# Unread products of constant tables ahead of four waits of TensorE in a two-layer GIN and mixture-of-experts kernel

## The chip, the cores and the metric

One NeuronCore of a Trainium2 chip runs the whole kernel. The metric is the device time of one execution in microseconds (us), compared as the median of several executions. Engines are named as the profile names them: PE is TensorE (PEld its weight loads, which run beside the products), DVE is VectorE, ACT is ScalarE, POOL is GpSimd, SP is SyncE, which here only issues DMAs.

## The reference, cut to what matters

```python
def gin(x, src, dst, W1, b1, gamma, beta, W2, b2):
    agg = segment_sum(x[src], dst, 6250)
    h = relu(batchnorm((x + agg) @ W1 + b1, gamma, beta))
    return relu(h @ W2 + b2)
h = batchnorm(layernorm(x), g0, b0)          # 6250 nodes x 256
h = relu(gin(h, src, dst, W1a, b1a, g1, bt1, W1b, b1b))
x = x + relu(gin(h, src, dst, W2a, b2a, g2, bt2, W2b, b2b))
x = x + ffn(layernorm(x))    # shared gelu FFN + top 2 of 8 experts
```

There are 106250 directed edges, self loops among them. The batch norms need the mean and variance over all 6250 nodes before any node can go on: that is where the engines run dry. The change touches only the stretches around these statistics.

## The kernel before, in words

The nodes are 50 tiles of 125; most loops go over 25 chunks of two tiles. Each engine has its own program written out in order, and semaphores are the only link between them: `wait_ge(semaphore, value)` holds the engine that meets it, and with it everything behind it in that engine's program.

1. **Front.** ACT normalises rows, PE transposes them (`turn`, L1131), ACT copies them back (`keep_turned0`, L867), DVE gathers the batch norm's statistics (L1558) and aggregates them (L1582). Then PE's `first_product` (L1179) multiplies each chunk, staged by ACT (`stage_h0`, L891, two calls a chunk), by W1a; ACT copies the result (`keep_h0`, L896) and DVE makes the low part (L1602). Eight products make a chunk. Two buffers alternate. Between chunks, from chunk 10 on, PE turns edge keys (L1158, L1159) and, from chunk 13 on, multiplies one-hot matrices (`build_pair`, L1169) into a table of edge counts, tile by tile; ACT copies them out (`keep_counts`, L928). POOL prepares the keys meanwhile (L716 to L729), and DVE sums the valid ones (L1515).
2. **Aggregation, layer 0.** Thirty of the fifty tiles are summed as dense count matrices times all features: `apply` (L1233), 50 products a tile, one a step. The counts of a tile are laid out as float by ACT and DVE in five blocks (`lay_counts`, L964 and L1671). The other twenty go by gathered rows (`add_slot`, L1246; the gathers are POOL's, L757). In the first 13 steps PE also builds a pair of count windows a step, for tile 1, with some for tile 2; three PSUM banks hold such pairs until ACT has kept them.
3. **Transition, layer 0.** After the last sum is transposed (`turn_sum`, L1260), DVE aggregates the statistics (L1582), ACT takes the root (L882), DVE makes scale and shift (L1585 to L1588), ACT applies them with relu (`relu_norm`, L1010), and PE goes through `inner_product` (L1284) and `next_product` (L1293) with DVE's `keep_inner` (L1743) between. The values come back from DRAM by SP's DMAs (`z_tiles`, L611).
4. **Aggregation, layer 1**, with counts loaded back from DRAM, and no building.
5. **Transition, layer 1.** The same chain, then `last_product` (L1302), DVE's `take_y` (L1759, L1764), which adds the original rows of x, loaded again by SP (L615), row statistics, and row normalisation.
6. **The FFN**: shared part (L1347, L1362) and experts (L1402, L1416), the last 980 us or so.

PE's program has, ahead of the four places that the change touches: the last `turn` and then the wait for `feat0` (first product); a wait for `const_ready`, the branch over a fallback that is not taken, and an increment of `applied`, which lets ACT and DVE lay the first counts (aggregation, once a layer); and the end of the step loop, once a layer, followed by the wait for the weights. PSUM bank 6 is first used after the first product has begun (edge keys, count windows); bank 7 holds sums of odd dense tiles, the last of which has been read when the last `turn_sum` of a dense tile runs. The tables `IOTAL` (128x128 fp16 with a stride of two elements) and `IOTAK` (128 x 500 fp16) are constants of the front, laid down by DVE at the start; `IOTAL` lies in the `gnn` arena.

Of the kernel before, what the change touches and what calls it, by code (L numbers as in the profile page):

```python
# [36 lines left out]
KEYS = TILES * WIN  # L37
# [45 lines left out]
def slots_due(g):  # L83

    return min(SLOT_TILES * SLOTS, max(0, (g - LAG) * SLOT_TILES * SLOTS // (STEPS - LAG - TAIL)))


def slot_tiles(g):
    return slots_due(g) // SLOTS


def pairs_due(g):


    return min(DENSE * PAIRS, PAIRS + min(PAIRS, g) + PAIRS * g // TILES)
# [59 lines left out]
def build(nc, x, src, dst, srcf, dstf, vecs, w1a, w1b, w2a, w2b, rows, wr, w1s, w2s, b1, w1p, w2p, b2p, out):  # L155
# [10 lines left out]
    with ExitStack() as ctx:  # L166
        def sb(name, shape, dt=F32):
            return ctx.enter_context(nc.sbuf_tensor(name, shape, dt))
# [61 lines left out]
        def gnn_as(name, shape, dt, words):  # L230
            return nc.alloc_sbuf_tensor_at(name, [128, *shape], dt, offset=E_AT + 4 * room(words=words))
# [22 lines left out]
        IOTAL = gnn_as("iota_low", (128, 2), F16, 128)  # L254
# [98 lines left out]
        IOTAK = sb("IOTAK", [128, KEYS, 2], F16)  # L353
# [32 lines left out]
        PS = ctx.enter_context(nc.psum_tensor("PS", [128, 8, 512], F32))  # L386
# [63 lines left out]
        def wait_count(eng, semaphore, value):  # L450

            if isinstance(value, int) and value <= 0:
                return
            eng.wait_ge(semaphore, value)
# [26 lines left out]
        def any_edges(eng):  # L481

            start = eng.value_load(ANYI[0:1, 0:1], min_val=0, max_val=GROUPS)
            stop = eng.value_load(ANYI[0:1, 1:2], min_val=0, max_val=GROUPS)
            return start, stop
# [635 lines left out]
        def _(pe):  # L1121
# [16 lines left out]
            for c in range(SIDES):  # L1138
                for j in range(8):
                    t = nc.tensor.matmul(below_psum[:, c, :], BELOW[0:LAST_ROWS, j, c, :], ONES16[0:LAST_ROWS, :],  # L1140
                                         start=j == 0, stop=j == 7)
# [21 lines left out]
            def build_pair(pair):  # L1163
                quad = QUADS * (pair // PAIRS) + pair % PAIRS // 2
                pe.wait_ge(windows_hot, 2 * quad + 2)
                wait_count(pe, counts_kept, pair - COUNT_BANKS + 1)
                first = 2 * (pair % PAIRS) % QUAD
                for w in range(min(2, WINDOWS - 2 * (pair % PAIRS))):
                    t = nc.tensor.matmul(count_psum[pair % COUNT_BANKS][:, w * KEYS:(w + 1) * KEYS],  # L1169
                                         LO_[:, quad % QUADS_AHEAD, first // 2, :, w], MV_[:, quad % QUADS_AHEAD, first // 2, :, w],  # L1170
                                         start=True, stop=True)
                t.then_inc(built, 1)

            def first_product(c, p):
# [5 lines left out]
                                             W1A[:, k, :], start=k == 0, stop=k == KD - 1)  # L1180
                t.then_inc(h0_made, 1)

            pe.wait_ge(feat0, CHUNKS)
            pe.wait_ge(gnnw_in, 16)
            for c in range(CHUNKS):
# [5 lines left out]
                if c == KEYS_AT + KEY_BANKS:  # L1191
                    pe.wait_ge(good_ready, 1)
                    start, stop = any_edges(pe)
# [4 lines left out]
            for layer in range(2):  # L1198
# [20 lines left out]
                    pe.wait_ge(any_done, GROUPS * TILES * (layer + 1) + 1)  # L1219

                pe.sem_inc(applied, 1)

                def apply(i, h, layer=layer, rows_ready=rows_ready):
                    n = DENSE * layer + i
                    if i == 0 and h % 2 == 0:
                        pe.wait_ge(rows_ready, h // 2 + 1)
                    if h == 0:
                        wait_count(pe, sum_ready[0], n - 1)
                    if h % BH == 0 and h // BH in ACT_BLOCKS[layer]:
                        pe.wait_ge(laid_act, act_laid(layer, i) + ACT_BLOCKS[layer].index(h // BH) + 1)  # L1230
                    elif h % BH == 0:
                        pe.wait_ge(laid_dve, dve_laid(layer, i) + DVE_BLOCKS[layer].index(h // BH) + 1)
                    t = nc.tensor.matmul(sum_psum[0][i % 2], A32[0:NODE, h, :], H2[0:NODE, h, :],  # L1233
                                         start=h == 0, stop=h == TILES - 1)
                    if h % BH == BH - 1:
                        t.then_inc(applied, 1)

                def add_slot(s, layer=layer):
                    j, k = divmod(s, SLOTS)
                    q, n = s // PER, SLOT_TILES * SLOTS * layer + s  # L1240
                    if s % PER == 0:
                        pe.wait_ge(gathered[layer][q % RING], 16 * PER * (q // RING + 1))
                    if k == 0:
                        wait_count(pe, sum_ready[1], SLOT_TILES * layer + j - 1)
                    pe.wait_ge(hot_ready, n + 1)
                    nc.tensor.matmul(sum_psum[1][j % 2], HOT[:, n % HOTS, 0:NODE], GATHERED[:, q % RING, s % PER, :],  # L1246
                                     start=k == 0, stop=False).then_inc(slot_used, 1)
                    if k == SLOTS - 1:
                        nc.tensor.matmul(sum_psum[1][j % 2], IDENTR[0:NODE, 0:NODE], H2[0:NODE, DENSE + j, :],
                                         start=False, stop=True).then_inc(summed_slots, 1)  # L1250
# [3 lines left out]
                def turn_sum(side, turns=turns):  # L1254
                    pe.wait_ge(sum_ready[side], turns[side] + 1)
                    for s in range(2):
                        wait_count(pe, z_kept[s], KD * turns[s])
                    turns[side] += 1
                    for k in range(KD):
                        t = nc.tensor.transpose(z_psum[side][:, k, :], SUM[side][:, k * 128:(k + 1) * 128],  # L1260
                                                IDENT[0:NODE, 0:NODE])
                    t.then_inc(sum_turned[side], 1)

                for g in range(STEPS + AFTER):
                    i, h = divmod(g, TILES)
                    if i < DENSE:
                        apply(i, h)
                    if layer == 0:
                        for pair in range(pairs_due(g), pairs_due(g + 1)):
                            build_pair(pair)  # L1270
                    for s in range(slots_due(g), slots_due(g + 1)):
                        add_slot(s)
                    if h == 6 and i > 0:
                        turn_sum(0)
                    for n in range(slot_tiles(g - 6), slot_tiles(g - 5)):
                        turn_sum(1)


                def inner_product(c, p):
# [735 lines left out]
```

## Time and profile before

| what | us |
|---|---|
| median of 3 executions | 2323.51 |
| lowest, highest | 2319.72, 2325.26 |
| the profiled execution, its own time | 2319.23 |
| its span, first to last instruction | 2317.5 |

The profile is of one execution. Its times are counted from the first instruction; 1.73 us of the execution lie outside the span. Busy time of PE is the time in which at least one product is in flight, as modelled from the records. PEclk is the clock that the throttle granted TensorE, as a share of 2.4 GHz: 0.50 is 1.2 GHz. The record of it begins with the first change that the profiler saw.

### The profile page before, as it was taken

The page shows a single profiled execution, that of the slowest core. Times are in us where ns is not written, and L with a number is a line of the kernel's source. Part 1 is how long each engine was busy: PE and PEld are TensorE (multiplying, and loading weights), DVE is VectorE, ACT ScalarE, POOL GpSimd, SP SyncE. Part 2 cuts the span into 40 slices and gives each one's busy share as a digit, 9 for nine tenths or more (in the row PEclk, how much of TensorE's full clock was granted, in tenths as well). Part 3 has the DMA queues.
Part 4 walks back from the last instruction along what each step waited for, and adds up shares of the span by engine and source line. Part 5 has one row for each costly group of instructions (what it writes and reads, how often), then busy time and mean ns, then how long its engine had stood idle before and what let it go on. Part 6 is the DMA issues. An engine that isn't in the chain of part 4 may idle for free.

```text
span 2317.5 us, 40013 instructions
## 1 busy us (share of the span) xinstructions
PE 2181.6 (94%) x13620; PEld 1862.6 (80%) x13621; DVE 1250.8 (54%) x3089; ACT 1228.3 (53%) x2176; POOL 1150.5 (50%) x1037
## 2 busy tenths in 40 slices
PE   3799999999989999999997989999999999999997
PEld 2566666666668777777776879999999999999997
DVE  8687776777734333333334875554455544455443
ACT  5676666666634444444443754545544554455443
POOL 4547777777730477777771348870022332233222
PEclk9999999999999999999999989999999999999998
DMA  6478888888885788888887523320223333233222
GB/s 146 142 243 261 266 266 265 269 257 264 267 272 177 220 280 278 270 273 279 277 265 217 119 64 103 107 70 18 72 51 83 78 81 79 46 78 82 44 44 37
DMA packets 188529, 388.89 MB, mean 168 GB/s; under 512 B 31023, under 2 KB 114785, under 8 KB 187530
## 3 DMA queue, kind: packets, MB, share of 16 engines
q0 software_dynamic: 86560, 219.08, 34.7%
q1 hardware_dynamic: 75507, 137.24, 19.0%
q10 hardware_dynamic: 26359, 31.26, 4.2%
q8 instruction: 56, 0.92, 0.2%
q14 instruction: 47, 0.39, 0.1%
HBM read 275.98 MB, written 111.41 MB: 167 GB/s over the span
## 4 chain that ended last, share of the span: by engine, by line
PE 67%; POOL 4%; DVE 4%; DMA 4%; issue 3%; ACT 1%; DVEq 0%; ACTq 0%; SPq 0%; POOLq 0%
PE PS L1233 18%; PE PS L1416 13%; PE PS L1402 11%; PE PS L1347 5%; PE PS L1246 5%; PE PS L1362 5%; POOL gathered_parts L757 4%; DMA gathered_parts<-table,gnn 3%; PE PS L1169 2%; PE PS L1284 2%; PE PS L1293 2%; PE PS L1302 1%; PE PS L1322 1%; PE PS L1385 1%; DVE shared_gelu_parts L1888 1%
## 5 line engine op out<-in xcount | busy, mean ns | idle before, releaser
L757 POOL DMA_INDIRECT gathered_parts<-table,gnn x720 | 729.4, 1013 | 409.7 <-issue 182.6
L1233 PE MATMUL PS<-parts,counts 125*125 125x512 f32 x3000 | 903.1, 406 | 6.8 <-ACT counts L964 6.8
L1233 PEld LDWEIGHTS PS<-parts,counts 125*125 125x125 f32 x3000 | 544.1, 187 | 118.3 <-issue 5.1
L1682 DVE TENSOR_SCALAR slot_hot<-gnn 128x125 fp32r<-128x125 f32 x720 | 219.8, 307 | 383.7 <-PE PS L1246 382.2
L834 POOL DMA_INDIRECT out<-H,TOKEN x104 | 182.9, 1758 | 454.3 <-DVE TOKEN L1950 421.4
L1085 ACT ACTIVATE FT<-PS,B 128x256 f32<-128x256 f32 x416 | 174.4, 473 | 300.3 <-PE PS L1402 292.2
L928 ACT CAST staged_counts<-PS 128x500 uint8<-128x500 f32 (+1 forms) x390 | 240.8, 625 | 161.3 <-PE PS L1169 158.6
L1416 PE MATMUL PS<-weight,slot_gelu_parts 128*128 128x256 f32 x2496 | 311.8, 284 | 7.6 <-DVE slot_gelu_parts L1932 7.6
L1416 PEld LDWEIGHTS PS<-weight,slot_gelu_parts 128*128 128x128 f32 x2496 | 302.1, 190 | 9.5 <-DVE slot_gelu_parts L1932 9.5
L1402 PE MATMUL PS<-slot_feat_parts,weight 128*128 128x256 f32 x2496 | 308.2, 283 | 0.5 <-issue 0.5
L1246 PE MATMUL PS<-gathered_parts,slot_hot 128*125 128x512 f32 x720 | 294.4, 409 | 11.3 <-DMA gathered_parts<-table,gnn 11.3
L1402 PEld LDWEIGHTS PS<-slot_feat_parts,weight 128*128 128x128 f32 x2496 | 303.0, 190 | 1.1 <-issue 1.1
L964 ACT CAST counts<-staged_counts 125x1250 fp32r<-125x1250 uint8 x165 | 203.6, 1236 | 108.1 <-PE PS L1233 102.5
L1932 DVE TENSOR_TENSOR slot_gelu_parts<-FT,slot_gelu_parts 128x512 fp32r<-128x512 f32 x208 | 139.3, 694 | 188.6 <-ACT slot_gelu_parts L1078 188.6
L1362 PE MATMUL PS<-shared_weight,shared_gelu_parts 128*125 128x256 f32 x1200 | 168.3, 292 | 19.3 <-DVE shared_gelu_parts L1888 14.2
L1362 PEld LDWEIGHTS PS<-shared_weight,shared_gelu_parts 128*125 128x125 f32 x1200 | 152.2, 192 | 33.1 <-DVE shared_gelu_parts L1888 27.3
L1246 PEld LDWEIGHTS PS<-gathered_parts,slot_hot 128*125 128x125 f32 x720 | 133.8, 186 | 43.5 <-DMA gathered_parts<-table,gnn 17.9
L1063 ACT ACTIVATE H<-PS,B 128x250 f32<-128x250 f32 x200 | 83.0, 468 | 154.2 <-PE PS L1347 150.7
L1169 PE MATMUL PS<-window_hot,low_hot 128*128 128x250 f16 x750 | 153.0, 282 | 2.4 <-DVE window_hot L1614 2.1
L1347 PE MATMUL PS<-shared_feat_parts,shared_weight 128*128 128x250 f32 x1200 | 144.6, 279 | 0.5 <-DVE TMP L1861 0.5
L964 ACT CAST counts<-restaged_counts 125x1250 fp32r<-125x1250 uint8 x75 | 92.4, 1237 | 95.7 <-PE PS L1233 95.2
L1347 PEld LDWEIGHTS PS<-shared_feat_parts,shared_weight 128*128 128x128 f32 x1200 | 142.0, 189 | 0.9 <-issue 0.6
(238 smaller groups left out, 2430.1 us busy)
## 6 DMA issues: line engine op xcount, KB each, us to landing
kept_counts<-staged_counts SPq DMA_DIRECT2D x30, 781.2 KB, 5.4
table<-parts SPq DMA_DIRECT2D x50, 448.0 KB
slots<-gnn ACTq DMA_DIRECT2D x54, 265.0 KB, 5.3
H<-slots SPq DMA_DIRECT2D x51, 265.0 KB, 2.7
z<-gnn SPq DMA_DIRECT2D x100, 125.0 KB, 6.3
restaged_counts<-kept_counts SPq DMA_DIRECT2D x15, 781.2 KB, 6.6
staged_counts<-kept_counts SPq DMA_DIRECT2D x15, 781.2 KB, 6.6
gathered_parts<-table,gnn POOLq DMA_INDIRECT x720, 4.5
```

Of the source, the lines that this page charges most:

```text
L757: nc.gpsimd.indirect_dma_start(out=GATHERED[:, q % RING, s % PER, :].bitcast(F32), out_offset=None, in_=tables[layer], in_offset=bass.Indi ...
L834: nc.gpsimd.indirect_dma_start(out=out, out_offset=bass.IndirectOffsetOnAxis(ap=TOKEN[:, h:h + 1], axis=0), in_=SLOTOUT[:, h, :], in_offse ...
L928: nc.scalar.copy(STAGED[tile % 2][:, :, 2 * WIN * p:2 * WIN * p + wide * WIN].rearrange("q h (w d) -> q h w d", d=WIN), count_psum[pair % ...
L964: nc.scalar.copy(A32[0:NODE, BH * b:BH * b + BH, :], staged_counts(layer, tile)[0:NODE, BH * b:BH * b + BH, :]).then_inc(laid_act, 1)
L1169: t = nc.tensor.matmul(count_psum[pair % COUNT_BANKS][:, w * KEYS:(w + 1) * KEYS], LO_[:, quad % QUADS_AHEAD, first // 2, :, w], MV_[:, qu ...
L1233: t = nc.tensor.matmul(sum_psum[0][i % 2], A32[0:NODE, h, :], H2[0:NODE, h, :], start=h == 0, stop=h == TILES - 1)
L1246: nc.tensor.matmul(sum_psum[1][j % 2], HOT[:, n % HOTS, 0:NODE], GATHERED[:, q % RING, s % PER, :], start=k == 0, stop=False).then_inc(slo ...
L1347: t = nc.tensor.matmul(hidden_psum[f], W1S[wp][:, k, f * 128:(f + 1) * 128], SHARED_FEAT[:, xp, k, :], start=k == 0 and n == 0, stop=k == ...
L1362: t = nc.tensor.matmul(ffn_psum[:, ds(c % 2, 1), i, :], SHARED_GELU[:, xp, f, i * NODE:(i + 1) * NODE], W2S[wp][:, f:f + 1, :], start=f == ...
L1402: t = nc.tensor.matmul(slot_hidden_psum[f], W1X[q][wp][:, k, f * 128:(f + 1) * 128], SLOTFEAT[:, xp, k, :], start=k == 0 and n == 0, stop= ...
L1416: t = nc.tensor.matmul(slot_ffn_psum[:, h, :], SLOTGELU[:, xp, f, h * 128:(h + 1) * 128], W2X[q][wp][:, f, :], start=f == 0 and n == 0, st ...
L1682: v.tensor_scalar(HOT[:, n % HOTS, 0:NODE], IOTAN, DREL[:, s:s + 1], None, ALU.is_equal)\
```

## The change

PE's program gets 86 products in four blocks, none of which is read by anyone: 20 ahead of the first product (bank 6), 18 ahead of the first aggregation (bank 7, layer 0 only), and 24 at the end of each layer's aggregation (bank 7). Each loads `IOTAL` as the weights and streams the 500 columns of `IOTAK`. No wait and no semaphore is added, and no other engine's program is touched.

```diff
+            def keep_warm(bank, count):
+
+                for _ in range(count):
+                    nc.tensor.matmul(PS[:, bank, 0:2 * KEYS], IOTAL[:, :, 0], IOTAK[:, :, :].rearrange("p k o -> p (k o)"),
+                                     start=True, stop=True)
+
+            keep_warm(6, 20)
             pe.wait_ge(feat0, CHUNKS)
             pe.wait_ge(gnnw_in, 16)
             for c in range(CHUNKS):
...
                 pe.sem_inc(applied, 1)
+                if layer == 0:
+                    keep_warm(7, 18)
...
                     for n in range(slot_tiles(g - 6), slot_tiles(g - 5)):
                         turn_sum(1)
+                keep_warm(7, 24)
```

## Rows read from the trace of the kernel before

**Rows 1.** The page: busy time and share of each engine, and the clock line.

```profile
PE 2181.6 (94%) x13620; PEld 1862.6 (80%) x13621; DVE 1250.8 (54%) x3089; ACT 1228.3 (53%) x2176; POOL 1150.5 (50%) x1037
...
PEclk9999999999999999999999989999999999999998
```

**Rows 2.** PE's waits: who waited for whom, us in total, times, longest.

```profile
PE PS L1284 <- ACT gnn L1010: 6.5, 1, 6.5
```

**Rows 3.** Timeline (start, length, engine, line) of PE about the first product, then later.

```profile
67.56 1.10 PE L1131 MATMUL PS<-IDENT,STAGE 125*128 125x125 f32 x4 [0.36 <-ACT STAGE L862]
73.98 17.59 PE L1179 MATMUL PS<-gnn 128*125 128x256 f32 x64 [5.32 <-ACT gnn L891]
...
1268.22 0.59 PE L1131 MATMUL PS<-IDENT,STAGE 125*128 125x125 f32 x4
```

**Rows 4.** Timeline, 77 to 97 us: ACT's copy of chunk 1, POOL's last key step, DVE's key sum.

```profile
80.66 0.59 ACT L896 CAST parts<-PS 125x512 fp32r<-125x512 f32 x1 [1.33 <-PE PS L1179]
...
90.58 1.99 POOL L729 TENSOR_TENSOR H<-H 128x768 f32<-128x768 f32 x1
...
96.96 0.94 DVE L1515 TENSOR_REDUCE GOOD<-H 125x1 f32<-125x768 f32 x1
```

**Rows 5.** Timeline of PE, 137 to 143 us: first steps of the aggregation.

```profile
137.25 0.76 PE L1233 MATMUL PS<-parts,counts 125*125 125x512 f32 x1 [4.88 <-ACT counts L964]
...
138.98 0.77 PE L1233 MATMUL PS<-parts,counts 125*125 125x512 f32 x1
...
139.85 0.77 PE L1233 MATMUL PS<-parts,counts 125*125 125x512 f32 x1
...
142.20 0.47 PE L1233 MATMUL PS<-parts,counts 125*125 125x512 f32 x1
...
142.67 0.47 PE L1233 MATMUL PS<-parts,counts 125*125 125x512 f32 x1
```

**Rows 6.** Timeline of ACT, 139 to 148 us.

```profile
139.28 1.65 ACT L928 CAST staged_counts<-PS 128x500 uint8<-128x500 f32 x3
141.10 6.13 ACT L928 CAST staged_counts<-PS 128x500 uint8<-128x500 f32 x12 [0.16 <-PE PS L1169]
```

**Rows 7.** Timeline, 770 to 776 us: end of the layer 0 transition.

```profile
770.34 3.62 PE L1293 MATMUL PS<-gnn 128*125 128x256 f32 x16
...
775.85 12.26 PE L1233 MATMUL PS<-parts,counts 125*125 125x512 f32 x45 [1.90 <-ACT counts L964]
```

**Rows 8.** Timeline, 681 to 692 us: start of the layer 0 transition.

```profile
681.66 1.95 SPq L611 DMA_DIRECT2D z_tiles<-z  x4
...
685.72 6.20 PE L1284 MATMUL PS<-gnn 128*128 128x250 f32 x16 [6.46 <-ACT gnn L1010]
...
689.50 0.86 DVE L1743 TENSOR_SCALAR gnn<-PS,VEC 128x250 f32<-128x250 f32 x2 [5.05 <-PE PS L1284]
```

**Rows 9.** DMA view, 679 to 700 us: KB each, median us from issue to landing.

```profile
z_tiles<-z SPq DMA_DIRECT2D x1, 1000.0 KB, 4.7
```

**Rows 10.** Windows: length, busy us (count) of PE, PEld, DVE, ACT, POOL; PEclk, DMA share, GB/s.

```profile
132.00:137.00 5.00, 0.37 (x4) 0.09 (x1) 4.67 (x10) 2.06 (x3) 0.00 (x0) 0.76 0.90 256
...
680.00:681.00 1.00, 0.00 (x0) 0.00 (x0) 0.97 (x3) 0.00 (x0) 0.00 (x0) 0.85 0.21 73
...
690.00:691.00 1.00, 1.00 (x4) 0.82 (x3) 0.36 (x1) 0.58 (x2) 0.00 (x0) 0.53 0.98 420
...
1247.00:1248.00 1.00, 0.00 (x0) 0.00 (x0) 0.93 (x1) 0.04 (x1) 0.00 (x0) 0.66 0.45 41
1254.00:1255.00 1.00, 1.00 (x6) 0.88 (x5) 0.77 (x2) 0.84 (x2) 0.00 (x0) 0.93 1.10 270
```

**Rows 11.** Timeline, 1250 to 1264 us: layer 1 transition, PE, then DVE.

```profile
1250.31 9.04 PE L1302 MATMUL PS<-gnn 128*125 128x256 f32 x32 [6.46 <-ACT gnn L1010]
1262.98 5.41 PE L1302 MATMUL PS<-gnn 128*125 128x256 f32 x16 [3.63 <-ACT gnn L1010]
...
1258.92 0.69 DVE L1759 TENSOR_TENSOR TMP<-PS,ROWS 125x512 f32<-125x512 f32 x1 [1.05 <-DMA X<-in_x]
```

## The prediction

> **What bounds the kernel now.** I read the page first: PE is busy 94% of the span, and the clock line shows nearly full clock [rows 1]. So there is little to win from the clock as a whole; what can be won lies in short stretches after a wait. The list of PE's waits names the longest of them, 6.5 us for ACT's relu at the layer 0 transition [rows 2]; the brackets of the timeline give the same for all four places: 5.3 us ahead of the first product, 4.9 us ahead of the first aggregation, 6.5 us at each transition [rows 3, 5, 8, 11]. An end of PE's work before a wait is the start behind it less that idle time. The question for each is the same: in which state does TensorE's clock come out of the wait, how long does it stay there, and does the work behind it wait for PE or for someone else. For that I read the timeline around each wait and the granted clock in windows.
>
> The clock's price comes from equal work at both levels. A step of the aggregation with one product of 512 columns and two of 250 goes from start to start in 0.87 us at 0.50 (138.98 to 139.85) and 0.47 us at 1.00 (142.20 to 142.67) [rows 5]. That is 1012 columns, so one added product of 500 columns should take about 0.43 us low and 0.23 us high, an estimate from columns. Sixteen products of the dense kind take 6.20 us from a cold start [rows 8] and 3.62 us at full clock [rows 7]: 2.6 us between them.
>
> When does the clock rise? Work began at 137.25, 685.72 and 1250.31 [rows 5, 8, 11]. In a window the mean clock tells how much of it was at 1.00 and how much at 0.50, and this gives rises at 690.9 (clock 0.53 in 690 to 691) and 1254.1 (0.93) [rows 10], that is 5.2 and 3.8 us after the work began; at 137.25 the step's length has changed by 142.2, at most 5.0 us later [rows 5]. For the fall: 0.76 over 132 to 137 puts it at 134.6, 2.2 us after PE stopped at 132.4 [rows 5, 10]; 0.85 puts it at 680.7, 1.5 us after 679.25 [rows 8, 10]; 0.66 puts it at 1247.3, 3.5 us after 1243.84 [rows 10, 11]. So a gap of under a microsecond should not lower it.
>
> **The change part by part.** 86 products are added and nothing is taken away or made to wait. Each block runs while PE would stand still; it costs where it outlasts the wait and gains where the work behind it starts at full clock and someone waits for that work.
>
> *Ahead of the first product (20).* The transposes end at 68.66. Their groups of four take 1.10 us, the same form 0.59 us at 1268 [rows 3]: the clock is low here, whatever the page's clock line shows before its first record. The Trainium skill ("TensorE: Matmul & The Clock Gate", Part 4) says that transposes don't count as busy for the clock; this trace agrees, as they leave it low over some 50 us. The block starts at 68.7 low. With a rise after 4.8 us (between the 3.8 and 5.2 above and the nearly 6 that the first product seems to need, below), 11 products run at 0.43 and 9 at 0.23: 6.9 us, to 75.6, so it outlasts the wait, which ends at 73.98, by 1.6 us. Then 16 products take 3.6 us instead of 6.5 (73.98 to ACT's copy of chunk 1 at 80.66, less 0.2 for the handover [rows 3, 4]). Chunk 1 is copied at 79.4 instead of 80.66: **gain 1.3 us**. Bounds: a rise after 3.8 us gives 1.8; if the clock rises only once the 20 are out (8.6 us, to 77.3) it is a loss of 0.4. Does it carry? From 80 to 98 PE is the one waited for; POOL's keys end at 92.6 and DVE needs them at 96.96 [rows 4], so 4 us of slack stand against a shift of 1.3. After that keys, windows and counts follow each other on DVE, ACT and PE with nothing of fixed time, so I take it as carried in full.
>
> *Ahead of the first aggregation (18).* PE stops at 132.37. The branch before the block must be passed: at 775.85, in layer 1, PE is past the same branch at most 1.9 us after its last product [rows 7]. So the block starts between 132.4 and 134.3, and 18 x 0.23 = 4.2 us ends it between 136.6 and 138.5, against 137.25. The first steps then run at full clock: PE's own gain from 137.25 to about 141.4 would be some 2 us. But ACT is behind it: it lays counts until 139.28, then keeps pairs of windows, fifteen with only 0.16 us idle [rows 6], and PE can be just three pairs ahead. PE made faster waits for banks. **Gain 0.2 us**, by that idle time; bounds from 0.5 down to a loss of 0.5, if the block ends at 138.5 and the third pair comes late.
>
> *Transition of layer 0 (24).* PE is free at 679.25; 24 x 0.23 = 5.6 us ends at 684.9, 0.8 us ahead of the products at 685.72. The clock stays up over so short a gap. The first sixteen products save 2.6 us. Who is late next? DVE's copy of the first inner result takes 0.86 us and can start at 687.6 instead of waiting 1.9 us longer [rows 8]; it is done by 688.7, before PE wants it at 689.3. ACT's next relu needs z_tiles, whose transfers were issued from 681.66 on [rows 8]; one of 1 MB lands 4.7 us after its issue [rows 9], about 686.4. After this PE sets the pace, and the counts and gathers of layer 1 follow the last store. **Gain 2.6 us**, bounds 0 (held up by z_tiles) to 2.7.
>
> The products' own length matters here. By the Trainium skill (the same page, "Back-to-back issue gap") a stream of weight load and product with 512 columns sustains one per 131 ns; 24 of them would be done in 3.1 us, at 682.4, and leave a gap of 3.3 us. The steps of this trace say 0.23 us for one; the measurement decides. Should they be short after all, the clock could fall again before 685.72, as it did 1.5 us after PE stopped at 679.25: that is the third rival.
>
> *Transition of layer 1 (24).* The block runs from 1243.84 to 1249.4, ahead of 1250.31. PE saves up to 1.7 us, since it was low for 3.8 us and runs at little more than half speed there (3.8 x 0.45). But the work is not waited for: at 1258.92 DVE has stood 1.05 us for a DMA of X [rows 11]. Those transfers are issued by SP after the last sums, and no product of PE brings them forward. ACT's next relus, ahead of 1262.98, come behind DVE's statistics. **Gain 0**; bounds: 1.7 if the transfer were early, a loss of 1 if PE, now idle longer before 1262.98, finds the clock low for those 16 products (5.41 us against 3.62).
>
> Sum: 1.3 + 0.2 + 2.6 + 0 = 4.1 us. The profiled execution takes 2319.23, so 2315.1 for its like; it lies 4.3 us under the median of the runs shown, 2323.51, which becomes **2319.4**. That is 0.18%, just within the 0.2% (4.6 us) that a measurement of this kernel can tell from no change.
>
> **The rivals.**
>
> 1. *The gain of layer 1's transition carries too.* For it: PE is behind for 3.8 us here as elsewhere, and the transfer need not land at the same time in every execution. Against it: the DMA wait, 1.05 us long already [rows 11]. Sum 5.8 us: 2317.7, and faster by over 0.2%.
> 2. *The clock isn't lifted in time ahead of the first product.* The block is then 8.6 us, the first product late by 3.3 us but at full clock: a loss of 0.4 in place of 1.3. Sum 2.4 us: 2321.1. For it: a rise as late as 6 us after the first product began (its 16 products took 6.5 us, 2.9 over full clock, at 0.45 us lost for each us at the low one). Against: 4.8 us is more usual.
> 3. *Layer 0's transition gains nothing*: z_tiles late, or the products short and the clock down again. Sum 1.5 us: 2322.0.
> 4. *Slower: the products of constants do not do what they are there to do, as they neither raise nor hold the clock.* Then the first block ends at 77.3 with the first product as slow as before, +3.3. In the second the clock falls at 134.6 under way and it ends 1 us late, +0.5 behind ACT's slack. In the third, from 679.25, it falls at 680.7: 6 products at 0.23, 18 at 0.43 end at 688.4, +2.6 us, and the products stay low. The fourth ends 0.9 us late, within the DMA's 1.05. Together +6.4 us: 2329.9. It decides where the fall comes before a block's end. For it: nothing in the trace shows products of constants. Against it: fp16 products of one-hot tables stand among those that raised the clock between 137 and 142: two stand in each step of rows 5, between the products shown.
>
> **How the numbers follow.** Forecast 0.54; rival 1 0.12; rival 2 0.16; rival 3 0.11; rival 4 0.07. Which moment the rise comes at differs between executions (3.8 to 5.2 us here), worth about a microsecond at the first product and half at the transition, so the forecast itself spans 2317.5 to 2321.5 and passes 4.6 us in a third of its cases. Faster by over 0.2%: rival 1 and 0.20 of the forecast, with little else: 0.33. Slower: 0.06 from rival 4. Within 0.2%: 0.61. The range adds what the runs shown differ by about their median: from 2314.5 (rival 1 and a good run) to 2325.0, which leaves out rival 4 and the ends of the others.
>
> **What would show each step.** In the profile after: clock 1.00 in the windows before 137.25, 685.72 and 1250.31 of before, and an x64 group of L1179 some 2.5 us shorter than 17.59 that begins 1 to 2 us after ACT's second L891; ACT's fifteen copies at 139 to 147 as dense as before; L1284's first sixteen in 3.6 us and the time from the last L1260 to the first L1293 down by 2.6; at layer 1, DVE's wait for X grown from 1.05 to some 2.7 us. Wrong it would be if the DMA wait of layer 1 vanished, if added products took 0.13 or 0.43 us each throughout, or if L1293 still began 12.5 us after the last L1260.

## The result and the profile after

The change takes 2313.98 us at the median of 10 executions (2309.88 to 2318.22) against 2321.03 for the kernel before (10 executions, 2318.41 to 2326.94): ratio 0.9963, 95% interval 0.9953 to 0.9973. It is faster by 0.37%, 7.05 us by the medians, where 4.1 us and "within 0.2%" were forecast. Timed twice more with new executions of both kernels it came to 0.9977 (0.9967 to 0.9987) and 0.9973 (0.9963 to 0.9982), 6.2 and 7.3 us by the medians. The three intervals overlap from 0.9967 to 0.9973.

The profiled execution has a span of 2311.3 us against 2317.5. The page's clock line has lost its one 8 in the middle and kept only the last digit. That 8 is not one of the four places: it is the slice from 1332.6 to 1390.5 us, at the end of layer 1's transition and the start of the FFN, with a mean clock of 0.88 before and 0.91 after. A slice is 58 us long, too long to show a stretch of a few us, so the places are read from rows below.

```profile
PE 2191.4 (95%) x13706; PEld 1864.5 (81%) x13707; DVE 1249.3 (54%) x3089; ACT 1228.1 (53%) x2176; POOL 1153.4 (50%) x1037
...
PEclk9999999999999999999999999999999999999998
```

Behind it, PE's waits, to be read beside [rows 2] and the brackets of [rows 3, 5, 8, 11]. What is counted as waiting is shorter, as the added products fill it:

```profile
PE PS L1312 <- ACT gnn L1010: 7.8, 4, 3.9
PE PS L1242 <- ACT counts L964: 3.0, 2, 1.9
PE PS L1294 <- ACT gnn L1010: 1.4, 1, 1.4
PE PS L1179 <- ACT gnn L891: 1.3, 2, 1.0
```

The timeline of PE at the front, against [rows 3]. L1186 is the added product; lines behind it are moved down by 7 to 10.

```profile
67.67 1.10 PE L1131 MATMUL PS<-IDENT,STAGE 125*128 125x125 f32 x4 [0.36 <-ACT STAGE L862]
68.56 5.29 PE L1186 MATMUL PS<-IOTAK,iota_low 128*128 128x500 f16 x20
74.09 18.28 PE L1179 MATMUL PS<-gnn 128*125 128x256 f32 x80 [0.25 <-ACT gnn L891]
77.81 0.59 ACT L896 CAST parts<-PS 125x512 fp32r<-125x512 f32 x1 [0.16 <-PE PS L1179]
```

The block begins with the last transposes and is over after 5.3 us, ahead of the first product, which begins 0.1 us later than before and not 1.6. The last row is ACT's copy of chunk 1: it was at 80.66 [rows 4] and forecast for 79.4, and is now at 77.81, 2.9 us sooner. The low clock is the one thing the PEclk column can't show here, as its record begins with the first rise; that first record is at 70.38 us, 1.8 us into the block, where the kernel before has it at 79.96. The products say the same. Windows with the added products alone (PE busy us and count of products in flight):

```profile
68.60:70.40 1.80, 1.80 (x5) 0.72 (x5) 1.00 0.00 0
70.40:73.60 3.20, 3.20 (x17) 1.37 (x14) 1.00 0.00 0
```

The first five fill 1.8 us and seventeen (those at the edges counted twice) the next 3.2: 0.42 us from start to start, then 0.21.

At the aggregation the first step begins at 133.93, 3.3 us earlier than the 137.25 of [rows 5], and steps take 0.47 us from the first:

```profile
128.89 3.96 PE L1186 MATMUL PS<-IOTAK,iota_low 128*128 128x500 f16 x18
133.93 0.47 PE L1242 MATMUL PS<-parts,counts 125*125 125x512 f32 x1 [1.08 <-ACT counts L964]
...
136.73 0.90 PE L1169 MATMUL PS<-window_hot,low_hot 128*128 128x250 f16 x4 [0.91 <-ACT staged_counts L928]
```

The last row has the wait that took the place of the low clock: after three pairs PE has no free bank for 0.91 us, and ACT keeps the pairs one after another without a pause, against [rows 6]:

```profile
132.55 3.51 ACT L964 CAST counts<-staged_counts 125x1250 fp32r<-125x1250 uint8 x3 [2.63 <-DVE staged_counts L1687]
135.96 7.62 ACT L928 CAST staged_counts<-PS 128x500 uint8<-128x500 f32 x15
```

At the first transition the sixteen products take 3.62 us instead of 6.20, against [rows 8], and the clock is full from end to end (second fence: windows, PEclk third from the end):

```profile
675.56 5.23 PE L1186 MATMUL PS<-IOTAK,iota_low 128*128 128x500 f16 x24
682.19 3.62 PE L1294 MATMUL PS<-gnn 128*128 128x250 f32 x16 [1.40 <-ACT gnn L1010]
685.64 1.89 PE L1303 MATMUL PS<-gnn 128*125 128x256 f32 x8
```

```profile
675.00:681.00 6.00, 5.50 (x26) 2.52 (x26) 4.63 (x11) 0.96 (x4) 0.00 (x0) 1.00 0.43 139
681.00:686.00 5.00, 3.81 (x18) 3.46 (x19) 1.02 (x3) 3.10 (x6) 0.00 (x0) 1.00 1.02 435
1254.00:1255.00 1.00, 0.18 (x1) 0.19 (x2) 1.00 (x4) 1.00 (x3) 0.00 (x0) 0.90 1.10 264
1255.00:1258.00 3.00, 3.00 (x8) 2.33 (x9) 0.75 (x3) 1.83 (x4) 0.00 (x0) 0.50 1.11 275
```

The last two windows belong to layer 1's transition, where the gain is given back. Against [rows 11]:

```profile
1242.98 3.69 PE L1312 MATMUL PS<-gnn 128*125 128x256 f32 x16 [1.41 <-ACT gnn L1010]
1247.16 3.72 PE L1312 MATMUL PS<-gnn 128*125 128x256 f32 x16 [0.49 <-ACT gnn L1010]
1254.82 5.38 PE L1312 MATMUL PS<-gnn 128*125 128x256 f32 x16 [3.94 <-ACT gnn L1010]
```

```profile
1250.75 0.69 DVE L1769 TENSOR_TENSOR TMP<-PS,ROWS 125x512 f32<-125x512 f32 x1 [2.10 <-DMA X<-in_x]
...
1258.51 0.69 DVE L1769 TENSOR_TENSOR TMP<-PS,ROWS 125x512 f32<-125x512 f32 x1 [2.72 <-PE PS L1312]
```

DVE's wait for x has doubled to 2.10 us, PE comes back at 1254.82 into a low clock, takes 5.38 us for sixteen products, and DVE waits 2.72 us for it.

Leads of this profile over the one before, from the starts of the same instruction in both: 3.3 us at the first step of the aggregation, 3.6 at step 20, 6.1 at the first next product, 6.1 at layer 1's first step, 7.3 at its last transposed sum, 6.6 at the first shared product of the FFN, 6.2 at the end. The 1.2 us gained in layer 1's aggregation lie within that stage's scatter: it takes 466.0 to 468.1 us in all profiles of this study, with the change and without.

### The profile page after: what moved, and what is told of

Its sections match the earlier page's. It is cut to its first block, busy times and chain, and to the rows that moved or that the text cites. A ratio compares the mean times of both kernels' runs of the same rounds, so it can differ in the third digit from the quotient of the medians.

```text
span 2311.3 us, 40185 instructions
## 1 busy us (share of the span) xinstructions
PE 2191.4 (95%) x13706; PEld 1864.5 (81%) x13707; DVE 1249.3 (54%) x3089; ACT 1228.1 (53%) x2176; POOL 1153.4 (50%) x1037
## 4 chain that ended last, share of the span: by engine, by line
PE 67%; DVE 5%; DMA 4%; POOL 4%; issue 3%; ACT 1%; DVEq 0%; ACTq 0%; SPq 0%; POOLq 0%
PE PS L1242 18%; PE PS L1426 13%; PE PS L1412 11%; PE PS L1357 5%; PE PS L1255 5%; PE PS L1372 4%; POOL gathered_parts L757 4%; DMA gathered_parts<-table,gnn 3%; PE PS L1169 2%; PE PS L1303 2%; PE PS L1294 2%; PE PS L1312 1%; PE PS L1332 1%; PE PS L1395 1%; DVE shared_gelu_parts L1898 1%
## 5 line engine op out<-in xcount | busy, mean ns | idle before, releaser
L834 POOL DMA_INDIRECT out<-H,TOKEN x104 | 188.8, 1816 | 450.2 <-DVE TOKEN L1960 417.3
L1372 PE MATMUL PS<-shared_weight,shared_gelu_parts 128*125 128x256 f32 x1200 | 164.4, 288 | 18.2 <-DVE shared_gelu_parts L1898 12.7
L964 ACT CAST counts<-restaged_counts 125x1250 fp32r<-125x1250 uint8 x75 | 92.4, 1237 | 93.0 <-PE PS L1242 92.6
```

The costliest lines, as they stand in the source:

```text
L834: nc.gpsimd.indirect_dma_start(out=out, out_offset=bass.IndirectOffsetOnAxis(ap=TOKEN[:, h:h + 1], axis=0), in_=SLOTOUT[:, h, :], in_offse ...
L964: nc.scalar.copy(A32[0:NODE, BH * b:BH * b + BH, :], staged_counts(layer, tile)[0:NODE, BH * b:BH * b + BH, :]).then_inc(laid_act, 1)
L1372: t = nc.tensor.matmul(ffn_psum[:, ds(c % 2, 1), i, :], SHARED_GELU[:, xp, f, i * NODE:(i + 1) * NODE], W2S[wp][:, f:f + 1, :], start=f == ...
```

## The experiments

Each kernel was profiled once, and twelve of the sixteen were also timed beside the kernel before. "The change" is the kernel after. Of the 16 runs, those with the same question stand together.

### Each block alone

```diff
 first_only:   keep_warm(6, 20) ahead of the first product; the others left out
 agg_only:     keep_warm(7, 18) ahead of layer 0's aggregation; the others left out
 trans0_only:  keep_warm(7, 24) if layer == 0; the others left out
 trans1_only:  keep_warm(7, 24) if layer == 1; the others left out
```

> Only the 20 products ahead of the first product. Theory (each block is worth what the timeline shows at its place): the clock is up within 2 us of the block's start, the block is done before the first product's data are, and everything behind starts 3.3 us earlier, so the ratio is near 0.9986. Rival (the early rise was luck of one execution): the clock rises 4 to 5 us after the block begins, the block outlasts the wait by 1 to 2 us, the lead behind it is 1 to 2 us and the ratio 0.9993 or nearer to 1.

> Only the 18 products ahead of the first aggregation. Theory: ACT's laying and keeping of counts sets the pace there, so the clock stays up over the wait, the low stretch of 6.8 us is gone, and the lead behind step 13 is still only 0.2 us; ratio 1.000 within 0.0005. Rival (the low clock there cost its full 2 us): the lead is 2 us and the ratio 0.999.

> Only the 24 products at the end of layer 0's aggregation. Theory: the first sixteen inner products take 3.6 us in place of 6.2, the time from the last transposed sum to the first next product falls from 12.7 to 10.1 us, ratio 0.9989. Rival (the gain depends on the clock being up since the front): less than 1.5 us and a ratio over 0.9994.

> Only the 24 products at the end of layer 1's aggregation. Theory: DVE waits for the rows of x as before, only longer; PE, idle longer ahead of chunk 4, finds the clock low there as before; the lead at the shared part of the FFN is 0 within 1 us, ratio 1.000. Rival (the gain of 1.7 us carries through): ratio 0.9993 and a lead of 1.7 us at the first shared product.

| kernel | ratio (interval) | what the profile shows at the place |
|---|---|---|
| first_only | 0.9994 (0.9983 to 1.0005) | aggregation begins 2.6 us earlier; clock up 3.5 us into the block |
| agg_only | 0.9996 (0.9985 to 1.0006) | step 20 is 0.3 us earlier |
| trans0_only | 0.9992 (0.9982 to 1.0002) | last transposed sum to first next product 10.2 us, before 12.8 |
| trans1_only | 1.0010 (1.0001 to 1.0019) | stage from last transposed sum to last product 87.4 us, before 87.2 |

Blocks two and three did what the theory said, in the profile: 0.3 and 2.6 us. The first lies between theory and rival, and the fourth gives nothing. The timings are too coarse to rank them: each has an interval of some 2 us either way, and three of the four include 1. The fourth's just leaves 1 out, on the slower side.

### The change, and the change less one block

```diff
 all_again:    the change
 but_first:    -            keep_warm(6, 20)
 but_agg:      -                if layer == 0:
               -                    keep_warm(7, 18)
 but_trans1:   keep_warm(7, 24) only if layer == 0
```

> The change as it is, timed beside its own parts. If the four blocks just add up, the parts measured alone (0.9994, 0.9996, 0.9992, 1.0010) make 0.9992, within 0.001. Rival: 0.9963 holds, and the blocks together give 3 to 4 us more than the sum of their parts, so something beside the four leads is at work (less spread, fewer spells of low clock later).

> All blocks but the one ahead of the first product. If the leads of the timeline are the time: 2.5 to 3.3 us slower than the change, ratio 0.0012 above it. Rival (the lead of the front is lost again in waits for gathered rows and in the FFN): within 0.0005 of the change.

> All blocks but the one ahead of the first aggregation. Theory (ACT paces the first steps): 0.3 us, within 0.0005 of the change. Rival (the clock held up there is worth its low stretch): 2 us or 0.0009 above the change.

> All blocks but layer 1's. Theory from the run with this block alone (1.0010): the block gives nothing, since DVE waits for the rows of x, and costs 0.5 us or more, since PE then stands idle longer ahead of chunk 4 and comes out low; the kernel without it is equal to the change or up to 0.001 below it. Rival (the block carries): 1.7 us or 0.0007 above the change.

| kernel | ratio (interval) |
|---|---|
| all_again | 0.9977 (0.9967 to 0.9987) |
| but_first | 1.0001 (0.9990 to 1.0011) |
| but_agg | 0.9986 (0.9975 to 0.9997) |
| but_trans1 | 0.9984 (0.9975 to 0.9992) |

Without the first block 0.0024 of the time comes back (5.6 us), the most of the three, and twice what was expected. The other two differ from all_again by less than the intervals. For the fourth block the signs of its two tests disagree (alone slower by 0.0010, left out slower by 0.0007), so by time it stays open whether it is worth anything; by the profiles its stage takes 86.8 to 89.0 us in eight of the nine with this block and none behind it (mean 87.8; the ninth, kind_f32, took 92.6, and with it the mean is 88.4), and 86.5 to 89.3 in the five without (mean 87.7). No gain shows, as forecast, but the scatter of 3 us would hide one of less than a microsecond.

The profiles settle the size of the others, since a stage is the same program in all of them. From the last front transpose to the first step of the aggregation: 65.6, 65.6, 65.6 and 65.6 us in the change, all_again, all_third and but_agg, 66.5 in first_only, 66.7 in but_trans1, against 68.7 to 69.1 in the five kernels without the first block. That is 2.3 to 3.4 us. (Of three kernels further down, more_again has 65.6, more_warm 66.6 and mid_trans1 68.5, the last with a low spell in the front; the mean of all nine is 66.2, a gain of 2.7.) From the first step to step 100: 38.4 us in every profile with the second block in its place, 38.7 to 39.3 (mean 39.0) in the five without: 0.3 to 1.0 us. The larger values come where the clock rises late, as in first_only, 5.5 us after the first step:

```profile
134.69 0.76 PE L1240 MATMUL PS<-parts,counts 125*125 125x512 f32 x1 [4.88 <-ACT counts L964]
135.25 0.64 PE L1169 MATMUL PS<-window_hot,low_hot 128*128 128x250 f16 x2
135.55 0.77 PE L1240 MATMUL PS<-parts,counts 125*125 125x512 f32 x1
```

Each step takes 0.86 us there and ACT's slack is used up. From the last transposed sum to the first next product: 10.2 us with the third block, 12.7 to 13.1 without: 2.6 to 2.9 us.

The timings do not add up as the profiles do, and this stays open. The four parts alone multiply to 0.9992, where the change gave 0.9963, 0.9977 and 0.9973. The profile of but_first leads the one before by 2.9 us at the FFN's first shared product and 3.4 us at the end, which would be 0.9985, but its twelve executions give 1.0001 (0.9990 to 1.0011). A profile is one execution, and executions differ in more than the four places: those with a lower mean granted clock over the whole span take longer. In the change's first ten the shortest, 2309.88 us, has 0.994, and the two longest, 2317.6 and 2318.22, have 0.990 and 0.991. Of the 35 executions of the kernel before that were timed beside all_again, the 16 under 2322 us have 0.985 to 0.989 and the 9 over 2324 us have 0.983 to 0.985. So low spells elsewhere come and go by some microseconds. Whether the blocks also thin these out was not tried.

### Why the clock rose so soon in the first block

```diff
 late_blocks: each block behind the wait that it stood ahead of
-            keep_warm(6, 20)
             pe.wait_ge(feat0, CHUNKS)
             pe.wait_ge(gnnw_in, 16)
+            pe.wait_ge(h0_staged, KD)
+            keep_warm(6, 20)
...
+                    pe.wait_ge(laid_act, 1)
                     keep_warm(7, 18)
...
+                pe.wait_ge(relu_ready, KD * (CHUNKS * layer + 1))
                 keep_warm(7, 24)
```

> The four blocks moved behind the waits: each starts when the data of its first real product are there, after PE has stood still for 5 to 6.5 us. Asks why the clock rose 1.6 to 4.0 us after the first block began in five profiles, when the first product without a block needed 3.9 to 6.2 us. Theory (no pause ahead of it): the block is behind the transposes without a gap, and that work counts; started from a standstill, the same 20 products see the rise 3.5 to 6 us after they begin, at all four places. Rival (kind of product): 500 fp16 columns raise it sooner, so 1.6 to 4.0 us here as well. Each block delays its stage by its whole length, so the time is some 20 us over the change less what the clock gives.

The one execution took 2339.04 us, 25 us over the change's median, where some 20 less the clock's gain were expected. From a standstill the same fp16 products see the rise 5.5, 5.6, 5.2 and 3.8 us after they begin at the four places, as the theory had it. The first block, with only the added products in the windows:

```profile
74.40:79.40 5.00, 5.00 (x13) 1.82 (x13) 1.00 0.01 3
79.40:81.20 1.80, 1.80 (x9) 0.65 (x7) 1.00 0.00 0
```

Thirteen products fill 5 us, where the change needs 1.8 us for five before it is up. The kind of product is not what makes it early.

```diff
 kind_f32: 
-            keep_warm(6, 20)
+            for _ in range(32):
+                nc.tensor.matmul(PS[:, 6, 0:128], ONES[:, :], IDENT[:, :], start=True, stop=True)
```

> The first block made of 32 fp32 products of 128 columns (ones by the identity) in place of 20 fp16 ones of 500, in the same place; the other blocks stay. Theory (no pause ahead of it): the clock rises 1.6 to 4.0 us after the block begins, and the lead at the aggregation is 2.5 to 3.4 us. Rival (kind of product): 4 to 6 us after it begins or not before the first product, lead under 1.5 us.

The rise came 4.0 us after the block began, which fits both: the two ranges meet at 4. The block was badly sized, as each fp32 product of 128 columns shows as two records; it lasted until 78.3 and made the first product 4.2 us late:

```profile
68.26 1.09 PE L1131 MATMUL PS<-IDENT,STAGE 125*128 125x125 f32 x4 [0.36 <-ACT STAGE L862]
69.14 9.19 PE L1190 MATMUL PS<-IDENT,ONES 128*128 128x128 f32 x64
78.18 2.11 PE L1179 MATMUL PS<-gnn 128*125 128x256 f32 x9
```

In place of the expected lead of 2.5 to 3.4 us it begins the aggregation 1.7 us late, which says nothing of the clock.

```diff
 pause_a, pause_b:
+            pe.wait_ge(dve_bn, 2)
             keep_warm(6, 20)
```

> The change with the first block held back until the statistics are aggregated: PE stands still for 3 us between the transposes and the block, which begins at 71.6. Theory (what PE does right ahead of the block counts towards the rise): 3.5 to 6 us from the block's start to the rise. Rival (only the block's own products count, and the spread of 1.6 to 4.3 us is chance): 1.6 to 4.3 us.

> The same kernel as pause_a a second time, since one profile shows one rise. Theory: 3.5 to 6 us from the block's start to the rise. Rival: 1.6 to 4.3 us.

The rises come 5.2 and 4.8 us after the start, as the theory had it. The block then lasts 6.9 us (pause_a) and the first product is 4.9 us later than before:

```profile
68.03 1.09 PE L1131 MATMUL PS<-IDENT,STAGE 125*128 125x125 f32 x4 [0.36 <-ACT STAGE L862]
72.13 6.93 PE L1186 MATMUL PS<-IOTAK,iota_low 128*128 128x500 f16 x20 [3.00 <-DVE BN L1593]
78.89 5.32 PE L1179 MATMUL PS<-gnn 128*125 128x256 f32 x23
```

All profiles together: directly behind the transposes the rise came 1.6, 1.8, 2.0, 2.2, 2.8, 3.5, 3.8, 4.0, 4.0 and 4.3 us after the block's start (ten, mean 3.0). At the same place from a standstill it came 3.9 to 6.2 us after PE began, eight times, mean 5.4, be it with first products or with a block; at the other three places 3.5 to 6.0. The two groups overlap only from 3.9 to 4.3. So the theory stands: what PE did right ahead of the block counts. The transposes help, though some 50 us of them, in groups with pauses of 0.36 us and more, never raised the clock by themselves. Why the moment differs by over 2 us within each group was not tried.

### More of the same

```diff
 mid_trans1:
                 if s < CHUNKS:
                     last_product(s, s % 2)
+                if s == 3:
+                    keep_warm(7, 14)
 more_warm, more_again: this, and
-                if layer == 0:
-                    keep_warm(7, 18)
+                keep_warm(7, 8 if layer else 18)
```

> The change and 14 more products behind chunk 3 of layer 1's transition, where PE waits 3.9 us for ACT, which waits for DVE, which waits for x. Theory (the lead that layer 1's block gives is lost to the low clock that follows the longer wait): the low stretch after 1254.8 is gone, chunks 4 and 5 take 3.7 us in place of 5.4, the span from the last transposed sum to the last product is 86.0 in place of 86.9 to 88.8 us, ratio 0.0005 below the change. Rival (the stage is bound by DVE and ACT later on): no difference at the stage's end.

> As mid_trans1, and 8 products ahead of layer 1's aggregation too. The low stretch of 3.4 us in the first steps of layer 1 goes, but PE waits there for counts and gathered rows a little later, so its 1.5 us are worth at most 0.5. Theory: fastest of all, ratio near 0.997. Rival: equal to the change.

> The change as it is a third time, beside the kernel with two more blocks. Its ratios so far are 0.9963 and 0.9977; if both are draws of one value, 0.997 within 0.001.

> The kernel with 14 products more in layer 1's transition and 8 ahead of layer 1's aggregation, on the same chip as the change. If the low stretches that they remove were waited for: 1 to 2 us or 0.0004 to 0.0009 below the change. If DVE and ACT set that stage's end anyhow: equal within 0.0005.

Ratios: mid_trans1 0.9964 (0.9950 to 0.9977), more_warm 0.9962 (0.9948 to 0.9976), and side by side on one chip all_third 0.9973 (0.9963 to 0.9982), more_again 0.9971 (0.9960 to 0.9981). The place itself is mended, in more_again:

```profile
1247.82 3.72 PE L1311 MATMUL PS<-gnn 128*125 128x256 f32 x16 [0.89 <-ACT gnn L1010]
1251.37 3.11 PE L1186 MATMUL PS<-IOTAK,iota_low 128*128 128x500 f16 x14
1255.49 3.72 PE L1311 MATMUL PS<-gnn 128*125 128x256 f32 x16 [1.01 <-ACT gnn L1010]
```

From the first last_product to chunk 5's, 13.9 to 14.3 us in the three, against 13.8 to 16.4 (mean 15.5) in the nine with layer 1's block and none behind it. But the stage as a whole took 91.8 us (mid_trans1), 89.2 and 87.4: no better than without, and the expectation of 86.0 missed. In these three profiles DVE waits twice for the rows of x, 4.8 to 5.3 us together, against 2.1 us once in the change: part of what PE gains there is waited away again. Other low spells come later in the stage, 1313 to 1317 and 1323 to 1327 in mid_trans1. The side by side timing shows no difference, so the version with more blocks does not measurably beat the change. What else decides that stage's length was not tried.

## Why the prediction was wrong

**The bound and the places**: right. There are four stretches behind waits, each with a low clock in the kernel before, and a price per place by who waits for PE.

**The first block, 1.3 us forecast: mis-sized; this is the step that failed.** It measured 3.3 us in the profile after and 2.3 to 3.4 in eight of the nine profiles with the fp16 block in this place (0.4 in the ninth; mean 2.7). The step put the rise 4.8 us into the block, taking it from places where PE had stood still, and bounded it from below by 3.8. This block has no standstill ahead of it. The rise came after 1.6 to 4.3 us; in the profile after, 4.3 cold products of 0.42 us and 15.7 of 0.21 make 5.1 us, and the block fits the wait of 5.3. The sentence on what the Trainium skill says of transposes ("TensorE: Matmul & The Clock Gate", Part 4) misled: the trace agreed that transposes alone leave the clock low, but a block right behind them is up 2.4 us sooner on average than work from a standstill at the same place.

The moment of the rise is not the whole miss. In four of the nine profiles it came 3.5, 3.8, 4.0 and 4.3 us into the block, about the 3.8 us that the forecast priced at 1.8 us of gain. There the first product was 0.4 to 0.8 us late, and chunk 2 had a lead of 2.5, 2.4, 2.3 and 2.1 us. Two more terms were off: the block begins 0.2 us before the last transposes are over, and its products are shorter (the forecast's own terms make 6.8 us, where it says 6.9). In pause_b, where the rise did come 4.8 us into the block, the first product begins 6.6 us after the block does (71.89 to 78.49). From 68.45, 0.2 us ahead of 68.66, that is 75.05, 1.1 us late and not 1.6, which would leave 1.9 us of gain, an estimate. The earlier rise makes the rest. Last, where the first product is in time, the lead grows from 2.9 us at chunk 2 to 3.4 at chunk 11, counted from the last transposes. In that stretch PE also waits for DVE's low parts, at other chunks than before; what ended sooner there was not tried.

**A second size, that of an added product.** 0.23 us was estimated from the step's columns; 24 products start within 4.85 us, 0.21 each, and at the low clock they are 0.42 apart where 0.43 was said. The 0.131 us that the Trainium skill has for such a stream (the same page, "Back-to-back issue gap") did not occur here.

**The aggregation's block, 0.2 us**: right in its mechanism (ACT's copies pace the steps, and PE waits 0.91 us for a bank), and a little small: 0.3 to 1.0, since the low stretch can last longer than in the one profile that was read, and then ACT's slack is gone. PE was through the branch at once: the block began at 128.89, with the last window products.

**Layer 0's transition, 2.6 us**: right, 2.58 us, and DVE's and z_tiles' lateness did not come in between.

**Layer 1's transition, 0**: right by the profiles, open by time. The wait for x grew from 1.05 to 2.10 us rather than 2.7, as the transfer was 0.8 us sooner, and the bound on the loss side came true in part: low clock for the sixteen products behind the longer wait, 5.38 us.

**The sum.** 2.7 + 0.6 + 2.7 + 0 = 6.0 us by the means of all profiles, against 4.1, and 6.2 to 7.3 by the three pairs of medians. All of the miss but 0.5 us lies in the first block. The chance of 0.61 for "within 0.2%" hung on the first term. **The level**: 2319.4 was counted down from a median of three, 2323.51; ten executions have 2321.03. Of the 5.4 us between 2319.4 and 2313.98, 2.5 are this and 2.9 the size of the gain, and the lower end, 2314.5, was passed by 0.5.

Of the rivals, the first has a sum near what was measured, 5.8 us, but by the profiles its block gives nothing, so that is chance. The second (no rise in time) was the wrong way round, the third did not occur, and the fourth fell: the products of constants hold and raise the clock.

## What to carry to other kernels

Filler products pay where PE comes out of a wait and others wait for PE; where ACT or a DMA sets the pace behind the wait they give little or nothing, and a longer wait further on can bring the low clock back. Put them right behind real work, with no pause ahead of them, and let them end just before the wait does: the same twenty gained 2.7 us on average there, and when they began 3 us later the aggregation came 3.9 and 3.1 us late in two profiles (in the second, 1.7 of the 3.1 us are a low spell at 110.9). To size them, read the rise from places with the same thing ahead of them, and take more than one profile, as the moment of the rise differs by more than 2 us from one to the next.

## What the hardware showed that was not expected

Directly behind the transposes the rise came 1.6 to 4.3 us after a block's start, from a standstill 3.5 to 6.2 us at the four places: 3.9 to 6.2 at the same place, and 4.8 to 5.5 in the three profiles that also have the same products there. Once up, the clock can fall in the middle of steady but loose work: in three profiles it was low for 3.4 us within 106 to 118 us (108.2 in mid_trans1, 110.9 in pause_b, 113.9 in late_blocks), from 0.2 us before to 1 us behind the end of a wait of PE of 2.1 us for window_hot, and in mid_trans1 the lead at the aggregation was a loss of 0.8 us for it and for a late start. A fall can also come after work has begun again: at layer 1's first step in the kernel before, after a gap of 1.9 us, the clock was low from 776.3 to 779.7, 0.4 us behind the restart at 775.85.
